# A decoder layer on one core: linear attention by token, features on two array halves, half-precision projections, blank matmuls and a new order

### What does this kernel compute?

```python
def feature_map(x, orf):                       # orf: 64 x 16
    proj = x @ orf.T / d_k ** 0.25
    norm = jnp.sum(x * x, axis=-1, keepdims=True) / (2.0 * math.sqrt(d_k))
    return (jnp.exp(proj - norm) + EPS) / math.sqrt(m)

q = feature_map(split(x @ Wq.T + bq), orf)     # split: 16 heads of 16
k = feature_map(split(x @ Wk.T + bk), orf)
v = split(x @ Wv.T + bv)
kv = jnp.einsum('nlm,nld->nmd', k, v)
ksum = jnp.sum(k, axis=1)
buf = jnp.concatenate([kv, ksum[..., None]], axis=-1)
out = jnp.einsum('nlm,nmd->nld', q, buf)
out = out[..., :-1] / out[..., -1:]            # heads joined, then @ Wo.T + bo
...
x = _layernorm(x + _L0_attn_ref(...))
x = _layernorm(x + _L0_xattn_ref(x, ctx_1024, ctx_1024, mask, fc_w, fc_b))
x = _layernorm(x + _L0_ffn_ref(x, router_w, up_proj, down_proj))
```

### What was edited?

- The q, k and v projections of all batches but the first use float16 in two parts: x and the weights (scaled by 64) are each split into a high and a low part, and three products are summed. The new steps W.proj (ScalarE, VectorE) and X.split (ScalarE, GpSimd) make the parts.
- The layout of q and k in `qk` is other: each half of the 128 rows holds data of two heads and their squares, for four column blocks. The feature matmuls work with 64 rows each, in turn on the upper and the lower half, and write to two PSUM banks.
- The read of linear attention gives the output with tokens on the partitions at once. The copy to `ao` and the four transposes behind it are gone.
- VectorE adds the biases of q and k in two operations on all 128 partitions and ScalarE squares in four operations; before, VectorE did one operation, ScalarE four additions and one square.
- A step F.fill, a matmul of a blank (zero) tile with 512 columns into an experts' bank, stands in 27 places of HEAD.
- The order of the steps is new throughout HEAD, MAIN and TAIL.

```diff
 HEAD = """
-    A.qk A.high A.v A.k_features A.q_features A.low A.kv A.read A.normalize W.0 A.turn A.output W.1 A.apply A.pack
-    B.max0 B.max1 A.high A.low A.qk B.max2 B.max3 A.v B.max4 B.max5 B.max6 B.max7 B.max8 B.max9 B.max10 B.max11 W.2
...
+    F.fill A.high A.qk A.v A.low F.fill F.fill A.k_features F.fill A.q_features W.0 F.fill A.kv A.read A.normalize
+    F.fill F.fill W.1 A.turn A.output A.apply W.proj A.pack F.fill F.fill A.high B.max0 B.max1 B.max2 B.max3 F.fill
...
+            def fill(b, p):
+                if b == 0:
+                    pe.wait_ge(blank_ready, 1)
+                nc.tensor.matmul(pu[0][:], blank[:, 0:128], blank[:], start=True, stop=True)
...
             def a_qk(b, p):
...
+                            for m, (ws, xs) in enumerate(((wqk_l, xs_h), (wqk_h, xs_l), (wqk_h, xs_h))):
+                                for k in range(KT):
+                                    mm = nc.tensor.matmul(dst, ws[:, n, k, cols], xs[:, p, k],
+                                                          start=(m + k == 0), stop=(m == 2 and k == KT - 1))
...
             def a_k_features(b, p):
...
-                    for t in (2 * i, 2 * i + 1):
-                        mm = nc.tensor.matmul(pa[i][0:T, (t % 2) * 256:(t % 2) * 256 + 256], qk[:, 1, t], orf,
-                                              start=True, stop=True)
+                for s in range(4):
+                    for r in range(2):
+                        rows = slice(64 * r, 64 * r + 64)
+                        mm = nc.tensor.matmul(pa[r][0:T, s * 2 * M:(s + 1) * 2 * M], qk[rows, 1, s],
+                                              orf[rows, s % 2 * 2 * M:(s % 2 + 1) * 2 * M], start=True, stop=True)
...
             def a_q_features(b, p):
-                    mm = nc.tensor.matmul(pa[u][:, 0:4 * T], orf[:, u * 128:u * 128 + 128],
-                                          qk[:, 0].rearrange("p t n -> p (t n)"), start=True, stop=True)
...
+                        mm = nc.tensor.matmul(pa[r][:, o * 2 * T:(o + 1) * 2 * T], orf[rows, o * 2 * M:(o + 1) * 2 * M],
+                                              qk[rows, 0].rearrange("p (c o) t -> p o c t", o=2)[:, o], start=True, stop=True)
...
             def a_read(b, p):
-                    r, c = 64 * (j % 2), j // 2
-                    mm = nc.tensor.matmul(pa[1][r:r + 64, c * T:(c + 1) * T], bd[:, j], qf[:, j % 2, j // 2],
+                    mm = nc.tensor.matmul(pa[1][0:T, j * 2 * V1:(j + 1) * 2 * V1], qf[:, features_of(j) // 4, (j % 2) * 2 + j // 4], bd[:, j],
                                           start=True, stop=True)
...
-            def a_normalize(b, p):
-                for c in range(4):
-                    mm = nc.tensor.transpose(pa[0][0:T, c * 128:c * 128 + 128], ao[:, c], idn)
...
 VectorE
             def a_qk(b, p):
-                nc.vector.tensor_tensor(dst[:, :, 0], pa[0][0:64, 0:4 * T].rearrange("p (c t) -> p c t", c=4),
-                                        bqk[0:64].unsqueeze(2).to_broadcast([64, 4, T]), ALU.add).then_inc(qk_ready.sem, 1)
+                for o in range(2):
+                    nc.vector.scalar_tensor_tensor(out=qk[:].rearrange("p n (c o) t -> p o (n c) t", o=2)[:, o], in0=src,
+                                                   scalar=1.0 / WSCALE if b else 1.0, in1=bqk.unsqueeze(2).to_broadcast([128, 4, T]),
+                                                   op0=ALU.mult, op1=ALU.add).then_inc(qk_ready.sem, 1)
```

More of the change, by code:

```diff
@@ L59 @@
[L59 to L63, removed]
@@ new lines @@
+    F.fill F.fill W.1 A.turn A.output A.apply W.proj A.pack F.fill F.fill A.high B.max0 B.max1 B.max2 B.max3 F.fill
+    X.split W.2 B.max4 F.fill B.max5 A.qk B.max6 B.max7 F.fill A.v F.fill F.fill B.max8 F.fill B.max9 B.max10
+    B.max11 W.3 A.k_features F.fill F.fill F.fill B.max12 B.max13 B.max14 B.max15 W.4 A.q_features A.kv B.shift
+    A.read A.low B.unit0 B.unit1 A.normalize A.turn B.unit2 B.unit3 A.output W.5 B.unit4 B.values0 B.values1 B.unit5
+    B.unit6 B.unit7 B.values2 X.split B.unit8 B.unit9 B.values3 B.unit10 B.unit11 A.apply A.pack B.gather B.values4
@@ new lines @@
+    B.values5 B.max0 B.max1 T.normalize B.max2 A.qk F.fill F.fill T.turn B.max3 X.split A.v B.max4 B.max5 B.max6
+    B.max7 B.max8 B.max9 W.6 A.k_features B.max10 T.output W.7 F.fill A.q_features F.fill A.high F.fill T.apply
+    F.fill B.max11 A.kv B.max12 T.turn_x A.read A.normalize B.max13 T.logits B.max14 U B.max15 U A.turn B.shift V U
+    C.route1 C.route2 A.output B.unit0 B.unit1 U A.low B.unit2 B.values0 B.unit3 B.unit4 U B.unit5 H B.values1
+    A.apply B.unit6 B.unit7 U V A.pack B.values2 B.values3 B.unit8 B.unit9 C.route3 V C.route4 C.route5 C.route6 U U
@@ L73 @@
[L73 to L76, removed]
+    U H B.max15 H T.logits A.read C.route1 B.shift G C.route2 A.normalize D A.turn U A.low B.unit0 B.unit1 U H V G
@@ new lines @@
+    X.split V A.output A.apply C.route3 B.unit2 B.unit3 G D U B.values0 H B.values1 B.unit4 B.unit5 U U B.unit6
+    C.route4 C.route5 B.unit7 A.pack V D B.unit8 B.unit9 B.values2 B.values3 U C.route6 C.route7 B.unit10 G B.unit11
+    B.gather A.qk B.max0 V D B.max1 B.values4 B.values5 B.max2 U A.v B.max3 G B.max4 U T.normalize A.k_features
+    B.max5 B.max6 G H D U B.max7 B.max8 V U H T.turn V A.q_features B.max9 T.output U U B.max10 B.max11 G H H U
+    T.apply G D V B.max12 B.max13 U T.turn_x A.kv D G U B.max14 D V A.high
@@ L84 @@
[L84 to L87, removed]
+    U B.max15 H G T.logits H U C.route1 U D V B.shift G D V C.route2 G A.read H D B.unit0 U H A.normalize A.turn
@@ L173, in build @@
         idh = sb("idh", [128, 128], F16)
+        blank = sb("blank", [128, 512], F16)
         mask_i = sb("mask_i", [1, B * S2], I32)
@@ L270, in build @@
         qk_mm, v_mm = count("qk_mm"), count("v_mm")
+        xh_ready, xl_ready = count("xh_ready"), count("xl_ready")
         qk_ready, v_ready = count("qk_ready", 2), count("v_ready")
@@ L276, in build @@
         kv_mm, bd_ready = count("kv_mm"), count("bd_ready", 2)
-        ao_mm, ao_ready = count("ao_mm"), count("ao_ready")
-        aot_mm, rda_ready, an_ready = count("aot_mm"), count("rda_ready"), count("an_ready")
+        ao_mm = count("ao_mm")
+        rda_ready, an_ready = count("rda_ready"), count("an_ready")
         ant_mm, ant_ready = count("ant_mm"), count("ant_ready")
@@ L388, in a_qk @@
                     for c in range(KT):
[L389 to L392, removed]
+                        cols = slice(c * 128, c * 128 + 128)
+                        dst = pa[0][:, (n * KT + c) * T:(n * KT + c + 1) * T]
+                        if first:
+                            for k in range(KT):
+                                mm = nc.tensor.matmul(dst, wqk[:, n, k, cols], xc[:, p, k], start=(k == 0), stop=(k == KT - 1))
+                        else:
+                            for m, (ws, xs) in enumerate(((wqk_l, xs_h), (wqk_h, xs_l), (wqk_h, xs_h))):
+                                for k in range(KT):
+                                    mm = nc.tensor.matmul(dst, ws[:, n, k, cols], xs[:, p, k],
+                                                          start=(m + k == 0), stop=(m == 2 and k == KT - 1))
                 mm.then_inc(qk_mm.sem, 1)
@@ L397, in a_v @@
                     pe.wait_ge(v_weights_in, 16)
-                for k in range(KT):
-                    mm = nc.tensor.matmul(pa[1][0:T, 0:D], xc[:, p, k], wv[:, k], start=(k == 0), stop=(k == KT - 1))
+                    for k in range(KT):
+                        mm = nc.tensor.matmul(pa[1][0:T, 0:D], xc[:, p, k], wv[:, k], start=(k == 0), stop=(k == KT - 1))
+                else:
+                    for m, (xs, ws) in enumerate(((xs_h, wv_l), (xs_l, wv_h), (xs_h, wv_h))):
+                        for k in range(KT):
+                            mm = nc.tensor.matmul(pa[1][0:T, 0:D], xs[:, p, k], ws[:, k],
+                                                  start=(m + k == 0), stop=(m == 2 and k == KT - 1))
                 mm.then_inc(v_mm.sem, 1)
@@ L405, in a_k_features, with features_of @@
                 pe.wait_ge(squares.sem, squares.at(b))
-                for i in range(2):
-                    if i == 1:
-                        pe.wait_ge(v_ready.sem, v_ready.at(b))
-                    for t in (2 * i, 2 * i + 1):
-                        mm = nc.tensor.matmul(pa[i][0:T, (t % 2) * 256:(t % 2) * 256 + 256], qk[:, 1, t], orf,
-                                              start=True, stop=True)
-                    mm.then_inc(kf_mm.sem, 1)
-            def a_q_features(b, p):
-                for u in range(2):
-                    pe.wait_ge(kf_exp.sem, kf_exp.at(b, u + 1))
-                    mm = nc.tensor.matmul(pa[u][:, 0:4 * T], orf[:, u * 128:u * 128 + 128],
-                                          qk[:, 0].rearrange("p t n -> p (t n)"), start=True, stop=True)
-                    mm.then_inc(qf_mm.sem, 1)
+                pe.wait_ge(v_ready.sem, v_ready.at(b))
```

(73 more changed lines are left out.)

74 lines of the change are left out of this document (41 added, 33 removed).

### What does the profiler show before the change?

How to read it: one execution, slowest core, us unless ns; L and a number is a source line. 1 busy time by engine, 2 the same in 40 slices (tenths; PEclk the granted TensorE clock), 3 DMA queues, 4 the chain that set the end, 5 groups by cost and what they waited for, 6 DMA issues and landing times.

```text
span 336.1 us, 10388 instructions
## 1 busy us (share of the span) xinstructions
PE 303.3 (90%) x4080; PEld 260.7 (78%) x4080; DVE 241.4 (72%) x621; ACT 184.7 (55%) x411; POOL 101.2 (30%) x173
## 2 busy tenths in 40 slices
PE   5463876899999999999999999999999999999992
PEld 4341644667988899889987999799979988899991
DVE  5526675498857877777878686867787799577863
ACT  2352547874775664655663675466556552573340
POOL 7222051214222322252224321523043233133331
PEclk9695698999999999999999999999999999999997
DMA  7688042740123021402140123002100210000000
GB/s 258 232 235 280 14 127 76 224 128 2 31 68 104 2 54 33 125 2 52 38 125 2 32 54 99 33 8 66 57 11 4 53 34 2 2 2 18 2 16 14
DMA packets 14210, 22.84 MB, mean 68 GB/s; under 512 B 2321, under 2 KB 10577, under 8 KB 14161
## 3 DMA queue, kind: packets, MB, share of 16 engines
q1 hardware_dynamic: 13138, 21.27, 21.3%
q10 hardware_dynamic: 1024, 0.92, 0.9%
HBM read 16.60 MB, written 0.92 MB: 52 GB/s over the span
## 4 chain that ended last, share of the span: by engine, by line
PE 81%; DVE 8%; issue 4%; ACT 3%; POOL 2%; DMA 1%; POOLq 0%; ACTq 0%; SPq 0%; DVEq 0%
PE pu L582 21%; PE pd L600 12%; PE ps L519 6%; PE ppv L507 6%; PE ps L487 5%; PE pa L390 5%; PE pa L410 4%; PE pa L417 3%; DVE mx L849 3%; PE pa L462 3%; PE pa L428 3%; PE pa L439 2%; PE ppv L546 2%; PE ps L496 2%; PE pa L399 2%
## 5 line engine op out<-in xcount | busy, mean ns | idle before, releaser
L849 DVE TENSOR_REDUCE mx<-ps 112x1 f32<-112x375 f32 x128 | 65.4, 540 | 16.2 <-PE ps L487 16.0
L1049 POOL TENSOR_TENSOR hd_l<-hd,hd_h 128x224 f16<-128x224 f32 x64 | 40.0, 629 | 108.6 <-ACT hd_h L738 104.8
L582 PE MATMUL pu<-x2h,wex_l 128*128 128x112 f16 x512 | 67.1, 213 | 0.4 <-DVE hd L955 0.4
L582 PE MATMUL pu<-x2h,wex_h 128*128 128x112 f16 x512 | 67.0, 213 | 0.0
L582 PE MATMUL pu<-x2l,wex_h 128*128 128x112 f16 x512 | 67.0, 213 | 0.0
L695 ACT ACTIVATE pr<-ps 125x448 f32<-125x448 f32 x96 | 48.6, 543 | 19.0 <-PE ps L519 16.0
L582 PEld LDWEIGHTS pu<-x2h,wex_l 128*128 128x128 f16 x512 | 41.4, 98 | 4.3 <-issue 1.6
L935 DVE SCALAR_TENSOR_TENSOR acc<-pd,gate,acc 112x256 f32<-112x256 f32 x56 | 26.9, 481 | 21.4 <-PE pd L600 21.1
L727 ACT ACTIVATE th<-pu 128x224 f32<-128x224 f32 x64 | 22.9, 357 | 33.6 <-PE pu L582 32.6
L487 PE MATMUL ps<-kp,qp 128*112 128x375 f16 x128 | 37.8, 342 | 2.7 <-ACT qp L679 1.2
L582 PEld LDWEIGHTS pu<-x2h,wex_h 128*128 128x128 f16 x512 | 37.6, 98 | 0.0
(11 more groups left out here) (124 smaller groups left out, 585.2 us busy)
## 6 DMA issues: line engine op xcount, KB each, us to landing
wex<-in_w_experts SPq DMA_DIRECT2D x8, 768.0 KB, 5.5
vx<-in_ctx_rows SPq DMA_DIRECT2D x8, 408.0 KB, 3.2
kc<-in_ctx_cols SPq DMA_DIRECT2D x8, 375.0 KB, 4.3
kp<-kc_h SPq DMA_DIRECT2D x64, 46.9 KB, 2.0
x_both_in<-in_x_both SPq DMA_DIRECT2D x8, 240.0 KB, 3.6
kp<-kc_l SPq DMA_DIRECT2D x32, 46.9 KB, 2.4
out<-yo ACTq DMA_DIRECT2D x8, 112.0 KB, 1.9
tail_in<-in_w_tail SPq DMA_DIRECT2D x1, 776.0 KB, 7.2
```

The lines of the kernel that those rows point to most:

```text
L582: mm = nc.tensor.matmul(pu[e % 2][:, m * T:(m + 1) * T], ws[:, e, c:c + 128], xs[:, p, k], start=(n == 0), stop=(n == 3 * KT - 1))
L849: nc.vector.tensor_reduce(mx[:, h:h + 1], psc[h % 2][0:T, 0:S2], AX_X, ALU.max).then_inc(max_ready.sem, 1)
L1049: nc.gpsimd.tensor_tensor(hd_l[:, e % NH], hd[:, e % 2], hd_h[:, e % NH], ALU.subtract).then_inc(hd_low.sem, 1)
```

### How fast was the old version?

| | before |
|---|---|
| time of the profiled execution | 337.9 us |
| its span | 336.1 us |
| TensorE busy (matmuls) | 303.3 us, 90% |
| VectorE busy | 241.4 us, 72% |
| ScalarE busy | 184.7 us, 55% |
| GpSimd busy | 101.2 us, 30% |
| mean granted TensorE clock | 0.959 |

### What was predicted before the run?

The prediction took TensorE to bound the kernel from about 72 to 300 us, and a chain through all engines before that. 339.5 less 14 (steady stretch) and 9 (head) gave 316 us, range 306 to 328.

### Faster or slower?

Run time went up by 1.1%.

The change makes the kernel slower, by 1%: 341.41 us (median of 20 runs, 338.48 to 345.01) against 337.86 us (20 runs); the ratio to before is 1.0106, 95% interval 1.0079 to 1.0133. The profiled execution took 341.07 us with a span of 339.3 us.

The account below looks back on a forecast made before the run.

Parts of the forecast that it names:

- TensorE bounds the steady stretch: From about 72 to 300 us TensorE is busy without a gap, so what is taken from it shortens the kernel.
- Projections save 0.59 + 0.19 us a batch: Steady stretch: 24 half-precision q and k matmuls take 1.18 us (0.59 saved), the value projection 0.67 instead of 0.86 us.
- The features save 1.3 us a batch on TensorE: Steady stretch: matmuls on two halves of the rows partly work at once, counted as 1.3 of a possible 1.6 us.
- The read saves 0.7 us a batch: Steady stretch: linear attention's read keeps 16 passes with fewer columns and loses the transposes, saving 0.7 us a batch.
- Together 14 us: Steady stretch: projections, features and read save 2.8 us a batch; five batches in the full stretch give 14 us.
- Three batches of the head get 2 us shorter each, and blank matmuls lift the clock: 9 us: Head: three shorter chains, about 2 us each, a few us from the clock, less some for weight splitting: 9 us net.
- The strongest way to the other side (345 us): Halves run serially, blank matmuls and weight split delay the head, VectorE's queue limits: some 345 us; no chance of its own.
- the forecast 83%: Steady stretch: VectorE, with two wide operations where one was, is busy some 83% and could hold the order up.

### Why was the prediction wrong?

The prediction was 316 us, 25 us below the measured 341.4. It took 14 us off the steady stretch and 9 us off the head (the part up to the first expert matmul).

**The main cause.** What the change saves on TensorE, 1.2 us in each of the steady rounds (35.9 to 34.7 us), is lost again in the head, whose end moved from 80.1 to 85.9 us. The part that does it is the features on two halves: alone, in the order of the kernel before, it made the kernel 6.5 us slower (345.3 us against 338.8) and the head 7.3 us longer, while the half-precision projections alone made it 4.7 us faster (334.1 us). The read by token alone cost 1.6 us (340.4 us).

**What the features lose.** First, ScalarE squares in four operations of 0.57 us in a row, where one of 0.95 us stood, and in the head the features wait for them. Leaving out two of the four squares, with the clock held up by 58 blank matmuls, took 2.3 us off (337.2 to 334.9 us). Second, the clock: behind the features the matmuls of the first batch ran at half speed (the products of k and v took 1.89 instead of 1.11 us). With the 58 blank matmuls in the idle places TensorE ran at full speed there, and the kernel with the features alone fell from 345.3 to 337.2 us. But the kernel before with the same blank matmuls also fell, from 339.0 to 333.0 us. So with the clock held 4.1 of the 6.5 us remain, and the difference, some 2 us for the clock, is not clear of noise. Third, alternating between two PSUM banks: TensorE waited 3.1 us, in five batches, for the exponentials behind the q features, and 1.1 us in the fourth batch for VectorE to empty the second bank before the k features. The kernel before has neither wait. What each of these is worth in the time was measured for the squares alone.

**Step by step.**

- *TensorE bounds the steady stretch.* Right, before and after: from 140 to 180 us it was busy for 39.98 and then 39.66 of 40 us. The chain of waits has TensorE on it for 81% of the span and then for 64%, but where it passes through ScalarE's squares in the steady stretch TensorE had other matmuls to do.
- *Projections save 0.59 + 0.19 us a batch.* Right, and alone they kept all of it: a round fell from 35.9 to 35.0 us. The weights' split cost the head nothing (first expert matmul 80.2 us).
- *The features save 1.3 us a batch on TensorE.* Nearly right as a duration (k 1.73 to 1.13 us, q 1.50 to 1.03), wrong as a gain: alone they took 0.2 us off a round. The two halves seem to work at once in part: 16 passes of 128 columns took 1.13 us, 71 ns each, where 128 columns of a full pass had taken 108 (1.73 us for 8 passes of 256); that a pass of 64 rows is not quicker by itself was not tested. But both banks fill only at the end, so the exponentials that empty them start later. With the features alone TensorE waited 0.7 us a round for them. The Trainium skill, "TensorEngine Tiling (Array Packing)", section "PSUM Bottleneck", warns that tiling speeds up TensorE and not the emptying of PSUM; this trace agrees, with that wait of 0.7 us. In the changed kernel's own order other matmuls stand behind the q features, and the wait is gone from the steady rounds.
- *The read saves 0.7 us a batch.* Wrong: the term was mis-sized. The 16 passes have 34 columns instead of 112 but take 1.60 us, 100 ns each; the price was estimated by columns, and the columns did not set it. Read and transposes had taken 1.50 us. Each pass now loads 112 columns of weights instead of 64 (178 ns on record for a load, 137 before); that this sets the 100 ns was argued, not tested.
- *Together 14 us.* The terms as measured come to 0.1 us lost on the read and some 1.9 us saved on the rest; 1.2 us a round arrived, and from the first to the last expert matmul 2.7 us in all. Of what is missing, 1.9 us are idle time of TensorE between 100 and 120 us, where it had none before; its cause is open.
- *Three batches of the head get 2 us shorter each, and blank matmuls lift the clock: 9 us.* This failed most, by 15 us: the head got 5.8 us longer. It counted what the matmuls save and put nothing for the four squares in their path. From the start of the first k features to the packing, the first batch took 18.7 us before and 18.9 after, and these features started 1.8 us later. The change's 24 blank matmuls made no clear difference: without them the kernel took 342.4 us. The idea is sound, though: 58, placed where TensorE waits, took 6 us off the kernel before.
- *The strongest way to the other side (345 us)* named halves that run one after the other, the blank matmuls, the weight split and VectorE's queue. The passes of the halves got shorter, and blank matmuls and weight split cost nothing that was measured. VectorE was busy for 80% of the stretch from 140 to 180 us, near the forecast 83%, and TensorE waited for it 0.2 us there; what its two wide operations cost in the head was not tested alone. ScalarE's squares, the waits for the two banks and the clock in the head were not on the list.
- *The new order* was not weighed. With the old operations it cost 7.4 us (345.9 us); with the new ones, both without blank matmuls, it was 2.2 us better than the old order (342.4 against 344.6 us). So it does not explain the result.

**What stays open.** The read by token cost 1.6 us alone, but 4.4 us beside the new features and projections (344.6 us with it, 340.2 with the read as before, both in the old order); why was not tested. With all new operations in the old order, 58 blank matmuls took off 5.1 us but TensorE fell back to half clock all the same; whether more of them would win the rest was not tried.

### What carries over to other kernels?

A saving on the busiest engine counts where that engine is the limit; in a head where a batch goes through all engines in turn, a hop made longer (here four squares for one) can cost more than shorter matmuls give. Price each matmul by a row of its own shape, small ones above all, and not by its columns. Blank matmuls are worth trying in a head, but enough of them, in places where the trace shows TensorE waiting; here that and the half-precision projections, in the old order, gave 329.5 us, 3% faster than before.

### What was unexpected of the hardware?

Shorter matmuls did not leave the head sooner. In the kernel with the features alone TensorE's granted clock stayed at the lower level (1.2 GHz) for 30.7 us on end, from 11.1 us on, where before it had returned to 2.4 GHz between two stretches of 6.8 and 13.7 us. Ahead of the k features TensorE had been idle for 6.2 us (4.3 before), and then worked on them for 2.05 us (3.73 before). Whether the longer wait or the shorter work kept the clock low was not separated; with two of the four squares left out the wait was 5.0 us, and the clock stayed low all the same.

The record of the clock was also not always to be had: in the changed kernel without its blank matmuls it read full from 13 to 41 us while the first read took 3.17 us, twice its steady time. The Trainium skill, "TensorE: Matmul & The Clock Gate", section "Seeing it yourself", calls these records unreliable on trn2; this case agrees, and the durations were used instead.
